# The four lanes of an accumulator bank stored element by element instead of lane by lane

**Trace summary.** The page is one execution under the profiler, slowest core; times in us unless marked ns, Lnnn a source line. Parts: engine busy times, 40 slices in busy tenths (PEclk is TensorE's granted clock), DMA queues, the critical chain, the costliest instruction groups (busy, mean ns, idle before and its releaser), DMA issues.

```text
span 1374.7 us, 26056 instructions
## 1 busy us (share of the span) xinstructions
PE 1327.7 (97%) x5620; PEld 987.2 (72%) x5620; DVE 1106.5 (80%) x2978; ACT 810.9 (59%) x2805; POOL 1023.5 (74%) x870
## 2 busy tenths in 40 slices
PE   2699999999999999999999999999999999999998
PEld 1467777777777777777777777777777777777776
DVE  2369999888888888888888888888898887766563
ACT  1356666666666666666666666666666665555462
POOL 7598888878888778787887788878787876643341
PEclk9899999999999999999999999999999999999999
DMA  6532222222222222222122222221222222120000
GB/s 169 192 73 67 68 69 69 58 58 68 59 47 60 67 68 58 57 67 57 44 64 67 68 55 60 67 59 42 64 68 68 49 64 60 34 59 8 3 2 1
DMA packets 132158, 83.72 MB, mean 61 GB/s; under 512 B 93871, under 2 KB 99247, under 8 KB 131776
## 3 DMA queue, kind: packets, MB, share of 16 engines
q1 hardware_dynamic: 121792, 79.89, 20.9%
q0 software_dynamic: 10240, 2.64, 2.4%
HBM read 75.91 MB, written 3.94 MB: 58 GB/s over the span
## 4 chain that ended last, share of the span: by engine, by line
PE 90%; POOL 4%; issue 3%; DMA 1%; ACT 1%; DVE 1%; SPq 0%; DVEq 0%; ACTq 0%; POOLq 0%
PE Y L703 21%; PE Y L704 20%; PE Y L705 20%; PE pX L611 13%; PE pG L623 5%; PE pP L635 4%; POOL rows L314 2%; POOL acc L347 1%; PE pP L681 1%; PE pG L635 1%; PE pG L599 1%; PE pP L676 1%; PE pP L675 1%; DVE acc L429 1%; ACT scaled L545 1%
## 5 line engine op out<-in xcount | busy, mean ns | idle before, releaser
L545 ACT ACTIVATE scaled<-Y,eT 128x128 f32<-128x128 f32 x2560 | 729.3, 370 | 506.2 <-PE Y L705 499.2
L429 DVE SCALAR_TENSOR_TENSOR acc<-Y,eT,acc 128x128 f32<-128x128 f32 x2560 | 713.3, 342 | 193.6 <-PE Y L705 147.2
L703 PE MATMUL Y<-k1H,xH 128*128 128x512 f32 x1280 | 639.0, 499 | 7.9 <-DVE acc L429 5.9
L347 POOL TENSOR_TENSOR acc<-acc,scaled 128x512 f32<-128x512 f32 x384 | 505.4, 1316 | 77.3 <-ACT scaled L545 60.4
L705 PE MATMUL Y<-k1H,xL 128*128 128x512 f32 x1280 | 507.8, 397 | 0.0
L704 PE MATMUL Y<-k1L,xH 128*128 128x512 f32 x1280 | 507.7, 397 | 0.0
L314 POOL DMA_INDIRECT rows<-in_table,idx x300 | 300.4, 1001 | 48.9 <-issue 23.4
L703 PEld LDWEIGHTS Y<-k1H,xH 128*128 128x128 f32 x1280 | 242.8, 190 | 108.7 <-issue 47.7
L343 POOL TENSOR_TENSOR acc<-scaled 128x512 f32<-128x512 f32 x128 | 175.3, 1370 | 187.8 <-ACT scaled L545 185.8
L704 PEld LDWEIGHTS Y<-k1L,xH 128*128 128x128 f32 x1280 | 244.3, 191 | 87.2 <-issue 50.6
L705 PEld LDWEIGHTS Y<-k1H,xL 128*128 128x128 f32 x1280 | 241.7, 189 | 57.4
(11 more groups left out here) (69 smaller groups left out, 301.1 us busy)
## 6 DMA issues: line engine op xcount, KB each, us to landing
prod<-e SPq DMA_DIRECT2D x224, 240.0 KB
eRep<-e SPq DMA_DIRECT2D x32, 240.0 KB
rows<-in_table,idx POOLq DMA_INDIRECT x300
eBlk<-eT SPq DMA_DIRECT2D x256, 10.0 KB
e<-rows SPq DMA_DIRECT2D x192, 20.0 KB
G<-in_k SPq DMA_DIRECT2D x1, 2560.0 KB, 11.1
mixed<-e SPq DMA_DIRECT2D x32, 80.0 KB
k<-in_k SPq DMA_DIRECT2D x1, 2560.0 KB, 8.9
```

The source lines that it names most:

```text
L347: pool.tensor_tensor(total, total, scaled[:, i, :], ALU.add).then_inc(add_done, 1)
L429: dve.scalar_tensor_tensor(total, Y[s % RING][:, q * H:(q + 1) * H], eT[:, g % 2, c, m:m + 1], total, ALU.mult, ALU.add).then_inc(stt_done, 1)
L545: o = act.activation(scaled[:, a, q * H:(q + 1) * H], Y[s % RING][:, q * H:(q + 1) * H], ACT.Copy, scale=eT[:, g % 2, c, m:m + 1])
L703: pe.matmul(y_, xH[:, half, x], k1H[:, w], start=True, stop=False)
```

**Old kernel.**

- time, median of 3: 1378.51 us (1376.4 to 1378.84)
- profiled execution: 1376.55 us, span 1374.7 us
- TensorE matmul busy: 1327.7 us (97%), granted clock 0.99
- VectorE busy: 1106.5 us (80%)
- GpSimd busy: 1023.5 us (74%)
- ScalarE busy: 810.9 us (59%)

**Reference program.**

```python
def _L0_rec_ref(x0, k0, k1, k2):          # x0: [batch 1024, fields 40, 16]
    x = x0
    outputs = []
    for k in (k0, k1, k2):                # k: [128, H, 40]
        x = jnp.einsum('bhd,bmd,ohm->bod', x, x0, k)
        outputs.append(jnp.sum(x, axis=-1))
    return jnp.concatenate(outputs, axis=1)
e = jnp.stack([tbl_0[ids[:, 0]], ...], axis=1)
z = _L0_rec_ref(e, L0_rec_k0, L0_rec_k1, L0_rec_k2)
h = jnp.concatenate([z, dense_ctx], axis=1)
h = jnp.maximum(h @ W_top1 + b_top1, 0.0)
h = jnp.maximum(h @ W_top2 + b_top2, 0.0)
y = h @ W_top3
```

**Change tried.**

`acc` becomes [partition, buffer, H, lane] instead of [partition, buffer, lane, H]; ScalarE writes lane q of `scaled` at columns q, q+4, q+8, ..., and the fold reads and writes `acc` in the same way. GpSimd adds whole rows of 512 as before. `sum_x2` sums four neighbouring elements; before, it summed four elements 512 bytes apart. The count of instructions and their elements stay the same.

```diff
-        acc = sb("acc", [128, ACCS, BANK_M, H])
+        acc = sb("acc", [128, ACCS, H, BANK_M])
...
-                    total = acc[:, c % ACCS, :, :].rearrange("p a h -> p (a h)")
+                    total = acc[:, c % ACCS, :, :].rearrange("p h a -> p (h a)")
...
                 dve.tensor_reduce(x2[:, t % 2, :],
-                                  acc[:, t % ACCS, :, :].rearrange("p a h -> p h a"),
+                                  acc[:, t % ACCS, :, :],
                                   AX.X, ALU.add).then_inc(x2_ready, 1)
...
-                    total = acc[:, t % ACCS, q, :]
+                    total = acc[:, t % ACCS, :, q]
...
+            lanes = scaled[:, :, :].rearrange("p a (h q) -> p a h q", q=BANK_M)
...
-                        o = act.activation(scaled[:, a, q * H:(q + 1) * H],
+                        o = act.activation(lanes[:, a, :, q],
                                            Y[s % RING][:, q * H:(q + 1) * H], ACT.Copy,
                                            scale=eT[:, g % 2, c, m:m + 1])
```

**Outcome.** Slower: a run takes 1.3% more time than it did.

| | before | after |
|---|---|---|
| time, median | 1377.53 us | 1395.84 us |
| ratio to before | | 1.0134, 95% interval 1.0115 to 1.0153 |
| span of the profiled execution | 1374.7 us | 1393.8 us |
| VectorE busy | 1106.5 us | 1255.8 us |
| ScalarE busy | 810.9 us | 875.7 us |

Both medians are of runs taken side by side, so the time before differs a little from the one in the first table. One of the four executions of the kernel after took 2128.53 us, at a granted clock of 0.586; the ratio leaves it out. The kernel became 18.3 us slower, 1.3%: the interval lies wholly above 1, but by a threshold of 2% the two kernels count as the same. The forecast was 1452 us with 1377 to 1530: the time lies in the range, but the forecast move (75 us) is four times the measured one.

What follows compares the result with a forecast made beforehand. TensorE bounded the kernel before; VectorE was to bound it after: 792 + 178 - 36 = 934 us, at 97% busy 963, 7% more over about 1100 us of products, +77 us less a little ring slack: 1452 us, range 1377 to 1530.

Steps and rivals of the forecast that it cites:

- That VectorE becomes the bound: From 200 to 1100 us, VectorE, with 108 us to spare, gets 934 us of work and TensorE waits for its banks.
- The price of a stepped element: VectorE's folds: 0.76 ns per element, from 389 ns over 512 in the old sum over lanes; 97 ns more a fold.
- That ScalarE can bear its part: ScalarE's stepped activation writes: at 63% busy, it can bear as much more per activation as a fold, and more.
- the sum 934 us: VectorE's work in the 900 us stretch: 792 before, plus 178 for 1833 folds, less 36 for about 92 sums.
- the 97% it was divided by: VectorE's assumed busy share in the stretch, as it won't be busy in every gap: 963 us, 7% more.
- The other side, that 16 bytes would be free: Only the 512-byte step or reduction order costs; VectorE loses 50 us off the path, time stays 1378 us; no separate chance.
- the outcome that was given 0.24: Whole kernel: the time counts as the same, chance 0.24, against faster 0.05 and slower 0.71.
- the case that read and write pay one after the other: VectorE's folds: stepped read and write both pay in turn, and the time goes past 1550 us; no separate chance.

**Why the prediction was right in kind and wrong in size.**

**What set the measured time: VectorE's folds read their accumulator with a step of 16 bytes.** A fold of 128 elements went from 279 to 368 ns of VectorE time, VectorE from 88% to 98% busy in the stretch from 200 to 1100 us, and TensorE began to wait for its banks (891 us busy of 900 where it was 899, with 1.6% less done). With the folds alone made contiguous again the kernel took 1374.3 us; with the stepped read alone left in them 1395.2, with the stepped write alone 1376.2; the whole change took 1395.8, the kernel before 1377.5.

**That VectorE becomes the bound: right.** The prediction read from the trace that VectorE had 108 us to spare in those 900 and that the folds would use more. When the sum over lanes was given its old step of 512 bytes in the changed kernel, 50 us more of VectorE work, the time rose by 19.6 us; taking the same sums' extra work away where TensorE was the bound (folds contiguous) gained only 3 us.

**The price of a stepped element: nearly right, in part by luck.** It was taken from the old sum over lanes, 0.76 ns for each of 512 elements, so 97 ns a fold; 89 of busy time was measured, 0.69 ns an element, and 92 from start to start. The new sum was put at 679 ns and took 686. The sum over lanes reads with a step and writes contiguously, and since the fold pays for its read, it was the right row to go by. But its step was 512 bytes: that 16 bytes cost as much no row of the kernel before showed, and at 8 bytes it would have been nothing. The Trainium skill (SBUF — State Buffer, under Door 1: The DMA port swizzle) says that "SBUF has 16-byte cachelines", that full bandwidth needs at least two accesses to a line, and that each access that goes to a new line pays. For reads this kernel agrees: a step of 8 bytes left the fold at 342 ns, a step of 16 made it 445. The page gives no price and doesn't part reads from writes; here the stepped write alone added 24 ns to a fold's busy time and 31 to an activation's, but only 5 ns and 1 ns to the time from one start to the next.

**That ScalarE can bear its part: right.** Its activations grew from 368 to 482 ns in length, but only from 285 to 316 ns of busy time; with them alone made contiguous again the time did not fall (1398.6 us against 1395.8).

**The failed step: the sum 934 us, and the 97% it was divided by.** The prediction added to VectorE's 792 us in the stretch 178 for the folds, took off 36 for the sums, and held the rest as fixed. It put these 934 us against a stretch of 900 and took 97% as the most that VectorE could be busy, an assumption with no row behind it, which gave 963 us and +7%. Measured, for the same 1833 folds: 885 x 1833 / 1805 = 899 us of busy time at 98.3%, so 914 us, +1.6%. The pieces of the 49 us too much:

- Folds at 88 ns more in that stretch (662.7 / 1805 against 511.6 / 1833) for 97: 17 us of the 934.
- Products, held as fixed: 9 us (181.8 us for 161 of them before, 169.9 for 157 after, brought to the same work). A product is 0.69 us long when it runs alone, and up to 2.4 us in this kernel. The timeline of before shows why; the columns are start, length and instruction:

```profile
208.89 1.29 POOL L343 TENSOR_TENSOR acc<-scaled 128x512 f32<-128x512 f32 x1
208.92 1.81 DVE L393 TENSOR_TENSOR prod<-prod,eRep 120x512 f32<-120x512 f32 x1
...
210.25 1.62 POOL L347 TENSOR_TENSOR acc<-acc,scaled 128x512 f32<-128x512 f32 x1
```

  The product starts with GpSimd's add and ends 0.55 us after it; the next add starts under the product and takes 1.62 us instead of 1.29. The rows read as if one of the two engines waits while the other runs. The whole trace bears it out: the 88 products of before that meet no add of GpSimd take 674 to 694 ns each, and every longer one of the 224 meets one; a fold takes 330 to 354 ns with an add or without. No run took the adds away. The Trainium skill (SBUF — State Buffer, SBUF: two separate sides) says that within the engines only a port pair shared by GpSimd and VectorE causes contention, and these rows agree. So part of VectorE's busy time was waiting, and some of that waiting went when VectorE had more to do; why it shrinks was not tried (mean of a product 1100 ns before, 1025 after, 980 with the slower sums added).
- The other 9 us are mostly time that the groups count twice: the tail of a longer fold lies under the first part of the instruction behind it. In the stretch the groups add up to 30 us more than VectorE's busy time before, and to 41 after. Over the whole run the changes of folds, sums and products add up to 228.5 - 48.9 - 16.8 = 162.8 us, but VectorE's busy time grew by 149.3.
- Together these turn 934 into 899, and at 97% that would be 926 us. The last 12 us are the share: VectorE ran at 98.3%. Why it can come so near to full was not tried.

In a sum of this kind what counts is only what stands above the slack. The work was 4% too high (934 for 899), the move in the stretch came out at four and a half times its size (63 us for 14).

**The other side, that 16 bytes would be free,** is out, though the time did come out within 2%, the outcome that was given 0.24: not for that reason, but because the cost all but fitted into the slack. Out, too, is the case that read and write pay one after the other. They run side by side, and the read sets the pace.

**What to carry to other kernels.**

Before a layout is changed for a rare instruction, count who else touches it: here 128 sums over lanes gained 382 ns each and 2560 folds lost 89. With 4-byte elements a step of 16 bytes cost VectorE's read about 0.7 ns an element and a step of 8 bytes nothing, so for the folds two lanes interleaved are free where four are not. What an instruction costs a full engine is read from start to start; its length and its busy time also hold an end that the next one hides. When added work nearly fills an engine, forecast the overshoot and not the work: take the waits that its busy time hides out first, since an error of a few per cent in the work is one of several times in the move.

**What the runs showed of the hardware that was not expected.**

- A stepped write makes an instruction longer but hardly holds up the one behind it: VectorE's fold went from 341 to 426 ns in length and the next one started 5 ns later; ScalarE's activation went from 368 to 482 ns and the next one started 1 ns later.
- Read and write with a step in one fold don't add up: +86 ns and +24 ns of busy time alone, +89 together; from start to start +91, +5 and +92.
- In the kernel before, a product of two SBUF inputs took VectorE 674 to 694 ns when no add of GpSimd ran beside it, and up to 2377 ns when one did; the waiting counts as VectorE's busy time.
- The sum over four elements 512 bytes apart paid per element about what the fold paid at 16 bytes (0.75 and 0.69 ns); steps in between were not tried.
- With a step of 8 bytes VectorE's fold was unchanged (342 ns), while ScalarE's write was still 10 ns longer (378 against 368).
